# Window attention block: interleaved block tiles, maxima rows in the bias operand, a ring of three, and the first layernorm one unit ahead

**Profile.** How to read it: one execution, slowest core, us unless ns; L and a number is a source line. 1 busy time by engine, 2 the same in 40 slices (tenths; PEclk the granted TensorE clock), 3 DMA queues, 4 the chain that set the end, 5 groups by cost and what they waited for, 6 DMA issues and landing times. The chain is left out here.

```text
span 1144.7 us, 42172 instructions
## 1 busy us (share of the span) xinstructions
PE 887.1 (77%) x15236; PEld 696.8 (61%) x15236; DVE 883.7 (77%) x1673; ACT 620.5 (54%) x1608; POOL 735.0 (64%) x922
## 2 busy tenths in 40 slices
PE   1278877777777777777777777777787849999998
PEld 0156766666666666666666666666666635666665
DVE  5466777777777777777777777777777667999997
ACT  2145655555555555555555555555555544555554
POOL 3546666666666666666666666666666666777772
PEclk9998788888888888888888888888888967999999
DMA  2788889999888888889998888888977414555554
GB/s 78 67 97 103 92 96 94 94 92 92 94 92 98 99 94 90 94 95 94 92 95 91 94 100 99 90 92 94 99 93 84 59 22 82 114 119 113 119 113 107
DMA packets 437473, 106.66 MB, mean 93 GB/s; under 512 B 369218, under 2 KB 437091, under 8 KB 437420
## 3 DMA queue, kind: packets, MB, share of 16 engines
q1 hardware_dynamic: 437100, 105.87, 76.5%
q10 hardware_dynamic: 320, 0.07, 0.0%
HBM read 39.70 MB, written 38.54 MB: 68 GB/s over the span
## 5 line engine op out<-in xcount | busy, mean ns | idle before, releaser
L512 POOL TENSOR_TENSOR pl<-p 113x294 f16<-113x294 f32 x512 | 342.2, 685 | 193.8 <-ACT p L597 193.3
L597 ACT ACTIVATE p<-banks 113x294 f32<-113x294 f32 x512 | 204.6, 413 | 203.5 <-PE banks L752 203.2
L730 PE MATMUL banks<-bs,idt 113*128 113x294 f16 x512 | 166.6, 335 | 108.8 <-DVE rowmax L889 106.1
L889 DVE TENSOR_REDUCE rowmax<-banks 113x12 f32<-113x588 f32 x256 | 196.1, 766 | 28.3 <-PE banks L733 25.4
L768 PE MATMUL banks<-Vb,p 113*128 113x36 f16 x3072 | 159.5, 186 | 32.7 <-POOL pl L512 32.5
L768 PEld LDWEIGHTS banks<-Vb,p 113*128 113x128 bf16 x3072 | 145.6, 101 | 50.8 <-POOL pl L512 41.9
L733 PE MATMUL banks<-KS,QM 96*128 96x98 f16 x1536 | 169.2, 229 | 0.0
L314 POOL TENSOR_TENSOR rstd<-var,mhalf 112x7 f32<-112x7 f32 x64 | 95.5, 1492 | 114.5 <-ACT var L309 114.5
L752 PE MATMUL banks<-QM,KS 98*128 98x98 f16 x1536 | 158.3, 217 | 0.0
L749 PE MATMUL banks<-bt,both 113*128 113x294 f16 x512 | 156.0, 311 | 1.4 <-DMA QM<-mT 0.8
L733 PEld LDWEIGHTS banks<-KS,QM 96*128 96x128 f16 x1536 | 139.8, 110 | 27.0 <-issue 0.2
(11 more groups left out here) (145 smaller groups left out, 2403.6 us busy)
## 6 DMA issues: line engine op xcount, KB each, us to landing
qk_rows<-QKt SPq DMA_DIRECT2D x192, 147.0 KB, 2.4
QM<-qk_rows SPq DMA_DIRECT2D x128, 110.2 KB, 4.7
Vb<-Vn SPq DMA_DIRECT2D x128, 108.0 KB, 2.3
xres<-in_x SPq DMA_DIRECT2D x64, 147.0 KB, 4.9
KS<-qk_rows SPq DMA_DIRECT2D x128, 73.5 KB, 5.4
out_y<-ybuf SPq DMA_DIRECT2D x64, 147.0 KB, 2.2
KS<-qk_rows SPq DMA_DIRECT2D x128, 36.8 KB, 5.4
QM<-mT SPq DMA_DIRECT2D x128, 4.6 KB
```

The source lines that it names most:

```text
L512: nc.gpsimd.tensor_tensor(pl[q][:, :, k, 0:N], p32[q][:, :, k, 0:N], p_high(q)[:, :, k, 0:N], ALU.subtract).then_inc(s_pl, 1)
L597: nc.scalar.activation(p32[p // 2][:, :, p % 2, 0:N], st[p % 2][0:AP_, 0:2 * COLS].rearrange("p (h n) -> p h n", n=N), ACT.Exp, scale=1.0 ...
L730: nc.tensor.matmul(bank[:, 0:2 * COLS].rearrange("p (s i m) -> p s i m", s=HP, i=IMG), idt[0:AP_, :], src, start=True, stop=False, skip_gr ...
L889: nc.vector.tensor_reduce(rowmax[:, p:p + 2, :], sc[0:AP_, :, 0:2 * COLS].rearrange("p k (a n) -> p k a n", n=N), AX.X, ALU.max).then_inc( ...
```

**Timings so far.**

| what | value |
|---|---|
| time of the profiled execution | 1147.22 us |
| its span | 1144.7 us |
| PE, weight load, DVE, ACT, POOL busy over the span | 77%, 61%, 77%, 54%, 64% |
| DMA packets, of them under 512 B | 437473, 369218 |
| first phase ends, second begins | about 920 to 960 us |
| row-maximum instructions in 400 to 680 us (4 a unit) | 82, so 20.5 units, 13.66 us each |
| one residual write of `QKt` (L876), one of `xtok` (L329), same stretch | 557 ns, 1700 ns |

**Computes.**

```
xs   = roll(LN(x)*g1 + b1, (-3, -3));  xw = windows(xs)          # 1024 windows of 49 tokens
q,k,v = split(xw @ qkv_w + qkv_b)                                 # 6 heads x 8
attn = softmax(q*SCALE @ k^T + rpb[head] + MASK[window])          # 49 x 49 per head
x1   = x + roll(windows^-1((attn @ v) @ proj_w + proj_b), (3, 3))
y    = x1 + gelu((LN(x1)*g2 + b2) @ fc1_w + fc1_b) @ fc2_w + fc2_b   # 48 -> 192 -> 48
```

**Patch.**

- Scratch rows and block tiles hold four window columns interleaved (`QKt`, `QM` and `KS` get an innermost axis of 4), so one contiguous run of a load has 4*49 elements, 392 bytes, where it had 98. A matmul reads its column with a step of 8 bytes (`operand`). The residual write of `QKt` is two instructions of 196 columns where it was one of 392.
- The maxima rows are written into rows 49 and 50 of a copy of the bias table, `BT` (one for each parity of units), and `both` carries the constant; `QM` and `KS` lose two rows. The bias is copied in by DMA at the start and again for the last strip of units.
- `RING`, the number of `QM` and `KS` buffers, is 3 where it was 4; the loads wait for the transposed scores three units back. The loop body has 6 steps where it had 4.
- The first layernorm (sum, centre, square, rsqrt, scale, high and low part) runs one unit further ahead, and the start has steps -5 and -4. In each engine's order some pieces move.

```diff
-RING = 4
+RING = 3
+PHASES = 6
-        QKt = sba("QKt", [QK, 2, IMG, HALF], f16)
-        QM = [sba(f"QM{i}", [ROWS + IMG, HP * NWX, G, GP], f16) for i in range(RING)]
-        KS = [sba(f"KS{i}", [ROWS + IMG, HP * NWX, IMG, GP], f16) for i in range(RING)]
+        BT = [sba(f"BT{i}", [AP_, PAIRS, 2 * COLS], f16) for i in range(2)]
+        QKt = sba("QKt", [QK, 2, IMG, 2, N, 4], f16)
+        QM = [sba(f"QM{i}", [ROWS, HP * 2, G, GP, 4], f16) for i in range(RING)]
+        KS = [sba(f"KS{i}", [ROWS, HP * 2, IMG, GP, 4], f16) for i in range(RING)]
+        def operand(tile, rows, s, k, n):
+            at = tile[0:rows, s * 2 + k // 4, :, 0:n, k % 4]
+            return at.rearrange("r a n -> r (a n)") if n == GP else at
...
                 def load_blocks(u, b, upar):
-                    sp.wait_ge(s_stored, 16 * PARTS * done(u))
+                    wait(sp, s_st, PAIRS * done(u - RING))
...
-                        sp.dma_start(QM[b][g:ROWS:G, :, g, 0:N], src).then_inc(s_qm[b], 16)
+                        sp.dma_start(QM[b][g:ROWS:G, :, g, 0:N, :].rearrange("r a n k -> r a (n k)"), src).then_inc(s_qm[upar], 16)
...
# SP, one step: load_m_rows(t-1), load_blocks(t+1), load(t+5), load_values(t), store_rows(t+2) became
+                    sp.wait_ge(s_stored, 16 * PARTS * done(t + 1))
+                    load(t + 5, new)
+                    load_blocks(t + 1, (ring + 1) % RING, new)
+                    load_values(t, par)
+                    store_rows(t + 2, par)
+                    load_m_rows(t, par)
...
# PE, t_scores
-                    nc.tensor.matmul(bank[:, 0:2 * COLS], both[:, :, :].rearrange("p i m -> p (i m)"), bt[:, kind_of(u, p), :],
+                    nc.tensor.matmul(bank[:, 0:2 * COLS], both[:, :, :].rearrange("p i m -> p (i m)"), BT[upar][:, p, :],
...
-                                             KS[b][:, s * NWX + p, :, :].rearrange("r i m -> r (i m)"),
-                                             QM[b][:, s * NWX + p, :, 0:N], start=False, stop=True, skip_group_check=True)
+                                             operand(KS[b], ROWS, s, p, GP), operand(QM[b], ROWS, s, p, N), start=False, stop=True, skip_group_check=True)
...
# DVE, qk_low
+                    for q in range(2):
+                        high, low = (QKt[:, level, j, q, :, :].rearrange("r n k -> r k n") for level in range(2))
+                        src = (lin, aux)[j][0:QK, q * HALF // 2:(q + 1) * HALF // 2].rearrange("r (k n) -> r k n", n=N)
+                        i = nc.vector.scalar_tensor_tensor(low, src, SQ / (SX * SWT), high, ALU.mult, ALU.subtract)
...
# DVE, one step, before:
#   ln_sum(t+3) ln_low(t+2) rmax0 norm0(t-2) rmax2 residual(t-3) rmax4 ln_sumsq(t+3) norm1(t-2) rmax6
#   qk_low(t+2) sumsq2(t-4) o_low(t-2) v_low(t+1)
# after:
#   rmax0 norm0(t-2) rmax2 ln_sumsq(t+4) rmax4 ln_low(t+3) qk_low(t+2) norm1(t-2) rmax6
#   residual(t-3) o_low(t-2) sumsq2(t-4) ln_sum(t+5) v_low(t+1)
# PE, one step, before (s = scores, T = t_scores, pv = attention times values; units in brackets):
#   s1 T6[t-2] o_transp[t-3] pv1[t-2] s2 s3 T7 pv2 x_transp[t+2] out[t-3] s4 s5 T0[t-1] T1 qk0[t+2]
#   pv3[t-2] s6 s7 qk1 T2 T3 pv0[t-1] T4 m_transp v[t+1] T5 s0[t+1]
# after:
#   s1 T6[t-2] x_transp[t+2] T7 pv1[t-2] s2 s3 pv2 o_transp[t-3] s4 s5 qk0[t+2] T0[t-1] T1 qk1
#   pv3[t-2] s6 s7 out[t-3] T2 T3 T4 m_transp pv0[t-1] T5 s0[t+1] v[t+1]
```

More of the change, by code:

```diff
@@ L89, in wait, with q_loads_of, k_loads_of @@
         engine.wait_ge(semaphore, value)
[L92 to L99, removed]
+def q_loads_of(u, par):
+    return 8 * G * (u - par) + 16 * G
+def k_loads_of(u, par):
+    return 16 * IMG * (u - par) + 32 * IMG
 def v_blocks_of(u, par):
@@ L180, in swin_block_kernel @@
         s_stored = sem("qk_rows_stored")
[L181 to L184, removed]
+        s_qm = [sem(f"q_blocks_loaded{i}") for i in range(2)]
+        s_ks = [sem(f"k_blocks_loaded{i}") for i in range(2)]
+        s_both = sem("bias_selector_ready")
+        s_bias = sem("bias_blocks_loaded")
+        s_late = [sem(f"last_strip_bias_loaded{i}") for i in range(2)]
         s_zd = sem("blocks_cleared_by_vector")
@@ L387, in attention_phase @@
         def attention_phase(e, step, before):
-            for t in range(-3, LOOP):
+            for t in range(-5, LOOP):
                 if t in before:
                     before[t]()
[L392 to L395, removed]
+                step(t, t % PHASES)
+            with e.Fori(LOOP, LOOP_END, PHASES) as i:
+                for k in range(PHASES):
+                    step(i + k, (LOOP + k) % PHASES)
             for t in range(LOOP_END, UNITS + 4):
-                step(t, t % RING)
+                step(t, t % PHASES)
         block = actx.enter_context(nc.Block())
@@ L422, in _, with step, load_m_rows, load_bias @@
                 sp.dma_start(dst, src).then_inc(s_tabs, 16)
-            def step(t, ring):
-                par, new = ring % 2, 1 - ring % 2
-                def load_m_rows(u, b):
+            def step(t, phase):
+                par, new, ring = phase % 2, 1 - phase % 2, phase % RING
+                def load_m_rows(u, upar):
                     sp.wait_ge(s_mT, done(u))
                     for i in range(IMG):
-                        sp.dma_start(QM[b][ROWS + i:ROWS + i + 1, :, :, 0:N].rearrange("o a g n -> o (a g) n"),
-                                     mT[i * MR // 2:(i + 1) * MR // 2, :].rearrange("r (g n) -> r g n", g=G)[:, :, 0:N])\
-                          .then_inc(s_mrow, 16)
+                        sp.dma_start(BT[upar][N + i:N + i + 1, :, :].rearrange("o k (s c) -> o (k s) c", s=HP),
+                                     mT[i * MR // 2:(i + 1) * MR // 2, :, :].rearrange("r g n -> r (g n)")).then_inc(s_mrow, 16)
+                def load_bias(upar, strip, signal):
+                    for lo, hi in ((0, N), (GP, AP_)):
+                        for pairs, kind in ((slice(0, PAIRS - 1), 2 * strip), (slice(PAIRS - 1, PAIRS), 2 * strip + 1)):
+                            n = pairs.stop - pairs.start
+                            sp.dma_start(BT[upar][lo:hi, pairs, :], bt[lo:hi, kind:kind + 1, :].to_broadcast([hi - lo, n, 2 * COLS]))\
+                              .then_inc(signal, 16)
                 def load_blocks(u, b, upar):
-                    sp.wait_ge(s_stored, 16 * PARTS * done(u))
+                    wait(sp, s_st, PAIRS * done(u - RING))
                     rows = scratch[upar].rearrange("i b r n -> (i b r) n")
@@ L455, in load_values, with store_rows @@
                                      Vn[r, :, :, :].rearrange("p l a d -> p l (a d)")).then_inc(s_vb[upar], 16)
[L457 to L460, removed]
+                def store_rows(u, upar):
                     for level, part in ((0, 1), (0, 2), (1, 0)):
@@ L475, in step @@
                         sp.wait_ge(s_zp, 2)
-                    if isinstance(t, int) and t in (1, 2):
-                        sp.wait_ge(s_zd, t + 1)
+                    if isinstance(t, int) and t == 1:
+                        sp.wait_ge(s_zd, 2)
+                    sp.wait_ge(s_stored, 16 * PARTS * done(t + 1))
+                if exists(t + 5) and not (isinstance(t, int) and t < -3):
+                    if isinstance(t, int) and t + 5 in (2, 3):
+                        sp.wait_ge(s_x[new], 16)
+                    load(t + 5, new)
+                if exists(t + 1):
                     load_blocks(t + 1, (ring + 1) % RING, new)
                 if isinstance(t, int) and t == 0:
[L480 to L485, removed]
+                    sp.wait_ge(s_tables, 2)
+                    sp.wait_ge(s_zd, 2)
+                    for upar in range(2):
+                        load_bias(upar, 0, s_bias)
+                if isinstance(t, int) and t in (EDGE, EDGE + 1):
+                    if not exists(t + 1):
+                        sp.wait_ge(s_st, PAIRS * done(t - 2))
+                    load_bias(par, 1, s_late[par])
                 if exists(t):
@@ L503, in _, with step @@
             pool.wait_ge(s_pow, 1)
-            nc.gpsimd.memset(QM[1][:, :, :, :], 0.0).then_inc(s_zp, 1)
-            def step(t, ring):
-                par, new = ring % 2, 1 - ring % 2
+            nc.gpsimd.memset(QM[1][:, :, :, :, :], 0.0).then_inc(s_zp, 1)
+            def step(t, phase):
+                par, new, ring = phase % 2, 1 - phase % 2, phase % RING
                 def low(u, p):
@@ L527, in step @@
                     low(t - 2, 7)
+                if exists(t + 4):
+                    ln_rsqrt(pool, t + 5)
                 if exists(t - 1):
@@ L583, in qk_high @@
                         wait(act, s_stored, 16 * PARTS * done(t + 1))
-                    nc.scalar.activation(QKt[:, 0, j, :], (lin, aux)[j][0:QK, 0:HALF], ACT.Copy,
+                    nc.scalar.activation(QKt[:, 0, j, :, :, :].rearrange("r q n k -> r q k n"),
+                                         (lin, aux)[j][0:QK, 0:HALF].rearrange("r (q k n) -> r q k n", q=2, n=N), ACT.Copy,
```

(112 more changed lines are left out.)

142 lines of the change are left out of this document (42 added, 100 removed).

**Predicted.** A loop through the first layernorm set the 13.66 us unit; shedding pause and slow clock, with DVE's 10.5 us floor and short waits left, gives 12.6 us, about 63 us less over 64 units: 1088 us, range 1040 to 1146.

**After the run.** The kernel now needs 8.4% more time.

The kernel takes 1244.32 us (median of 4 runs, 1243.43 to 1245.69) where it took 1147.27 us: ratio 1.0844, 95% interval 1.0823 to 1.0864. It is slower by 97 us; 1088 us was forecast. The profiled execution took 1243.43 us, its span is 1241.6 us.

What follows compares the result with a forecast made beforehand.

Steps and rivals of the forecast that it cites:

- The layernorm one unit ahead: First layernorm computed one unit earlier so DVE finds its input ready: 12.6 us a unit, 1.05 us less, about 63 us overall.
- a shorter pause: PE's wait before a score matmul for late row maxima, 1.7 us a unit, lost at best.
- a clock that comes back: After PE's pause the granted clock is 0.54 for 3.7 us; at best a unit loses 1.5 us of slow clock.
- DVE's 10.5 us a unit as the floor: With pause and slow clock gone, DVE's own busy time of 10.5 us a unit limits the steady stretch.
- Two more residual instructions add perhaps 0.2 us.: Extra DVE residual instructions in each unit, put at perhaps 0.2 us above DVE's 10.5 us floor.
- I take matmuls whose operands step by 8 bytes as equally fast; no row shows it.: PE matmuls reading operands with an 8-byte step, assumed to cost no extra time.
- Shorter queues let the gain through rather than giving one: Transfers in 392-byte instead of 98-byte pieces, queues 88% busy, 12.0 us a unit: allow a shorter unit, give no gain themselves.
- The way to be slower: Three buffers delay block loads; first scores wait 1 us, PE's clock falls: 14.2 us a unit, 1180 us; slower 0.15.

**Why the prediction was wrong.**

The main cause is the interleaved layout's price on the compute side. ACT writes the projected q and k rows with a step of 8 bytes, 1072 ns in place of 490, and DVE writes the low part in two instructions that together take 1.07 us in place of one of 557 ns. This delays the last row maxima; TensorE pauses 1.3 us in every unit for them. With these writes contiguous and nothing else changed the pause was 0.3 us and the kernel took 1132.0 us in place of 1244.3 us. The second part is the matmuls that read with the 8-byte step; with them contiguous as well it took 1080.3 us. (Both kernels put q and k columns of other windows together and so leave out the right scores; instruction sizes, waits and transfers are those of the change.) The granted clock was 0.73 in the changed kernel, 0.89 with contiguous writes, but 0.74 with ACT's write alone contiguous, where the pause was already down to 0.4 us: how the clock and the pause hang together stays open.

Point by point:

- **The layernorm one unit ahead removes the pause for the row maxima, about 1.05 us a unit.** Right in what it names: the waits of the layernorm chain are gone. Once the scattered accesses were taken out, the kernel took 1080.3 us (forecast 1088), and a unit 12.9 us in the stretch from 400 to 680 us, 12.5 us over the whole first phase (row maxima from 51.0 to 845.3 us, before the change from 51.8 to 910.8 us; forecast 12.6 us). This is the sum of the new order, the early layernorm and the long runs; the layernorm alone was not run. Part of the closeness is luck: the prediction gave the gain to a shorter pause and a clock that comes back, with DVE's 10.5 us a unit as the floor. In that kernel the clock was 0.84, not above the 0.87 of before, TensorE still paused 0.8 us a unit for the last maxima, and DVE was busy only 9.4 us a unit, mostly because the low part of the normalized tokens took 498 ns where it had taken 1700 ns.
- **"Two more residual instructions add perhaps 0.2 us."** This is the step that failed. It counted instructions of DVE, and forgot that the ACT write before them has the same scattered output, and that both lie on the path from the projection to the last maxima. ACT grew by 0.58 us and DVE by about 0.5 us for each half, two halves a unit. Where the sum has 0.2 us, these writes were worth 1.7 us a unit (15.2 us with them, 13.6 us without) and 112 us in all. With ACT's write alone made contiguous the kernel took 1164.2 us, so 80 of the 112 us went with ACT's write.
- **"I take matmuls whose operands step by 8 bytes as equally fast; no row shows it."** Also wrong, a term put at nothing. Three of them took 0.26 us in place of 0.13 us at full clock, 16 groups a unit. Making the operands contiguous gave 52 us when the writes were contiguous, and 31 us when they were not, because part of the time saved became a longer pause. The Trainium skill, page "Advanced Engine Details and Errata", section "Memory Cachelines", says that SBUF has lines of 16 bytes and that at least two hits on a line are needed to absorb the access latency. An 8-byte step has two hits on a line, so by that rule these reads would be free; the measured 0.26 us against 0.13 us contradicts it for matmul operands, and the measurement decides.
- **Shorter queues let the gain through rather than giving one.** Borne out, and larger than the prediction made it sound. With the new order kept, and the writes of q and k, the layout of the block tiles, the operands and the 98-byte runs as before the change, the kernel took 1173.3 us: PE waited 0.85 us at a time for blocks, the DMA engines were 85% busy. With 392-byte runs and the same contiguous writes and operands it was 1080.3 us. So long runs are worth 93 us in this order. The Trainium skill, page "DMA: Bandwidth & Descriptors", section "Specifications", gives 512 bytes as the least transfer for the full line rate; both sizes are below it, and the trace shows a strong difference between them: block loads landed after 2.2 to 3.0 us with 392 bytes and 4.7 to 5.6 us with 98.
- **The way to be slower: three buffers make the first scores wait for the loads, 1180 us.** It did not happen in the changed kernel, where TensorE has no wait for blocks. With 98-byte runs it did, 0.85 us at a time, at 1173.3 us; but the issue of the loads waited as long for the buffers there as with 392-byte runs (33.6 and 33.8 us in 280 us), and what was new was a later store and a later landing. Whether a fourth buffer would have hidden them was not run.
- **Not in the prediction: the longer loop body.** With six steps in the loop TensorE pauses 3 us at each of its seven returns, with four it paused at none; with the loop written out the changed kernel took 1213.1 us. The 1080.3 us still contain seven such pauses, 26.4 us.

Laid end to end, the measured steps are these: the order, early layernorm, maxima rows in the bias, ring of three and loop of six add 26 us at 98-byte runs (1147.3 to 1173.3), long runs take 93 us off (to 1080.3), matmul operands with a step add 52 us (to 1132.0), scattered writes add 112 us (to 1244.3). The sum closes because each step starts where the last ended; in another order the parts would differ, as the operands show (31 us beside scattered writes, 52 us beside contiguous ones). The interleaving, bought for its transfers, cost 164 us to earn 93. Where the first 26 us come from was not isolated; pauses without a releaser (30.2 us of that kernel between 90 and 900 us, most of it at the returns of the loop; none before the change) and the wait for blocks (38.8 us, none before) are the candidates.

**What to carry to other kernels.**

A layout that makes transfers longer has to be priced at every engine that writes or reads it, first at the write that nobody changed on purpose: look up the chain from that write to the next pause of TensorE. A saving in transfers and a loss in access steps can both be large and hide each other, so time them apart; here 93 us off and 26, 52 and 112 us on stand under a sum of 97. And where the number of loop phases grows to fit a ring, look for pauses without a releaser once a turn.

**What the runs showed of the hardware that was not expected.**

- A matmul with f16 operands stepping 8 bytes takes nearly the same time at both clocks: three take 0.26 us at full and 0.28 us at the low clock, contiguous ones 0.13 us at full clock and 0.25 us at the low one. The time spent so counts as busy: TensorE was busy 84% of the span in place of 77%, with the same 15236 matmuls and in more time.
- An ACT copy of 96x392 from PSUM to f16 takes 1072 ns with an output step of 8 bytes and 492 ns contiguous; on DVE, an instruction of half as many columns with the step (196, 639 ns) takes longer than that of the whole contiguous row (392, 559 ns).
- The DVE write of `xtok` took 1700 ns before and 498 ns at its new place, with the same shapes. In the unit looked at, POOL worked on tensors of three hundred columns all through the long one, and on the 7-column power during the short one. POOL's own centring took 1012 ns in the first case and 749 ns in the second kernel. That the two engines hinder each other there was not tested.
- A loop body of six steps paused PE for 2.7 to 3.2 us at each of its seven returns (21.0 us), one of four steps at none of its eleven; written out in full there was no such pause.
- The granted clock stayed at 0.74 when TensorE's regular pause fell from 1.3 to 0.4 us a unit, and was 0.89 when a further edit brought it to 0.3 us. The pause's length alone does not tell the clock.
